# Cross-attention with two heads to a tile of 32 rows, maxima and sums in its free rows and columns, division by tokens, and routing in five parts

### What is the reference?

```python
def cross(x1, x2):                       # x1: (4, 512, 128), x2: (4, 77, 128); H = 16 heads of D = 8
    q = (x1 @ Wq.T).reshape(B, N, H, D).transpose(0, 2, 1, 3)
    k = (x2 @ Wk.T).reshape(B, M, H, D).transpose(0, 2, 1, 3)
    v = (x2 @ Wv.T).reshape(B, M, H, D).transpose(0, 2, 1, 3)
    q = layernorm(q, ln_g, ln_b)         # per head, over its 8 numbers
    k = layernorm(k, ln_g, ln_b)
    attn = softmax(einsum('bhnd,bhmd->bhnm', q, k))
    out = einsum('bhnm,bhmd->bhnd', attn, v).transpose(0, 2, 1, 3).reshape(B, N, C)
    return out @ Wp.T + bp
# then: logits = layernorm(x) @ gate_w.T ; top 2 of 8 experts by logits + lb_bias ;
# weights = sigmoid(logits) of those two, divided by their sum ; experts and a shared one, relu squared
```

### What was edited?

The heads of queries and keys lie two to a group of 32 rows, in two sets (`x_qT[f]` is 128 x 2 x 512). Rows 16 to 19 of each group are free. The negated maxima are written to such columns of `x_max`, and after the transposes VectorE adds the whole tile to `x_qT` (`x_shift`); the keys hold a 1 in the row that fits the head, so the one score matmul includes the maximum. The values have a column of ones, so the one weighted matmul includes the sum. The two sets of heads end in two banks; each is copied, transposed to tokens, divided by its sums (`x_norm`), transposed back and projected. A pair of heads of each set takes a probe matmul of 154 columns instead of one of 308 for four heads. The queries' transposes have twice as many tiles. `refine` and `head_multiply` of the last sequence's queries move within turn b = 1 from ahead of probe 2 to behind probe 6. The feed-forward part has five `relu` buffers instead of three, and routing is cut into five parts.

```diff
+        spaced = sb("spaced", [128, TB, 2, T])
 def x_probe_half(f, j):
     for i in range(2):
-        g = 2 * pair + i
-        rows = slice(g * XG * HD, (g + 1) * XG * HD)
-        ins = mm(psT[:, i, 0:XG * M], x_qT[rows, f, t * T:t * T + T],
-                 x_key[f][rows, g * XG:g * XG + XG, :].rearrange("p h j -> p (h j)"), start=True, stop=True)
+        ins = probe(psT[:, i, :], f, 2 * pair + i, t)
+def probe(to, f, g, t):
+    rows = slice(g * XG * HD, (g + 1) * XG * HD)
+    for i in range(2):
+        h = HH * i + 2 * g
+        ins = mm(to[:, i * 2 * M:(i + 1) * 2 * M], x_qT[f][rows, i, t * T:t * T + T],
+                 x_key[f][rows, h:h + 2, :].rearrange("p h j -> p (h j)"), start=True, stop=True)
 def x_scores(n):
     b, r = divmod(n, HQ)
     pe.wait_ge(xs_exp, n)
+    pe.wait_ge(x_shift_read, b + 1)
     for g in range(XG):
-        mm(psS[0:M, g, :], x_key[b][rows, g * XG + r, :], x_qT[rows, b, :], start=True, stop=False)
-    if r == 0:
-        pe.wait_ge(x_shift_read, b + 1)
-    for g in range(XG):
-        ins = mm(psS[0:M, g, :], cb["max_rows"][rows, r * M:r * M + M], x_shift[b % 2][rows, :],
-                 start=False, stop=True)
+        ins = mm(psS[0:M, g, :], x_key[b][rows, HH * (r // 2) + 2 * g + r % 2, :], x_qT[b][rows, r // 2, :],
+                 start=True, stop=True)
 def x_weigh(n):
-    for q in range(HQ):
-        mm(psM[32 * q:32 * q + 32, :], cb["sum_cols"][0:M, 32 * r:32 * r + 32], x_pT[n % 2][:, q, :],
-           start=(r == 0), stop=(r == HQ - 1))
-    for q in range(HQ):
-        ins = mm(psO[32 * q:32 * q + 32, :], V_now[0:M, b, HQ * q + r, :], x_pT[n % 2][:, q, :],
-                 start=(r == 0), stop=(r == HQ - 1))
+    if r == 0:
+        pe.wait_ge(x_normed[0], b)
+    if r == 2:
+        pe.wait_ge(x_added, b)
+    bank = (psO, psM)[r // 2]
+    for g in range(XG):
+        ins = mm(bank[32 * g:32 * g + 32, :], V_now[0:M, b, HH * (r // 2) + 2 * g + r % 2, :],
+                 x_pT[n % 2][:, g, :], start=(r % 2 == 0), stop=(r % 2 == 1))
+def x_by_tokens(b, i):                  # TensorE, four transposes for each set
+    pe.wait_ge(x_o_copied[i], b + 1)
+    for t in range(TB):
+        ins = nc.tensor.transpose((psO, psM)[i][:, t * T:t * T + T], x_o[i][:, t * T:t * T + T], ident)
+def x_back(b):                          # TensorE, four transposes for each sequence
+    for t in range(TB):
+        ins = nc.tensor.transpose(psM[:, t * T:t * T + T], x_out[:, t, :], ident)
+def x_shift(f):                         # VectorE; replaces ScalarE's copy_shift
+    dve.wait_ge(x_shift_ready, f + 1)
+    dve.wait_ge(x_probe_ready, probes(f + 1))
+    v.tensor_tensor(x_qT[f], psT[:, 1, :].unsqueeze(1).to_broadcast([128, 2, S]), x_qT[f], ALU.add)
-def x_inverse(b, part, parts=2):        # reciprocal of 128 x 256, twice a sequence
-def x_scale(b, parts=2):                # multiply of 128 x 512
+def x_norm(b, i):                       # VectorE, for each set
+    v.reciprocal(x_rec[i], bank[:, :, 2 * HD:2 * HD + 2])
+    for r in range(2):
+        ins = v.tensor_tensor(x_out[..., r, :], bank[:, :, r * HD:r * HD + HD], rec[:, :, :, r], ALU.mult)
 # VectorE's order of work in the turns of sequence b
-    if b == 1:
-        refine(stat, TB * H, B + 2 * B)
-        head_multiply(stage_flat, xc_flat, stat, 128, TB * H)
     ...
     x_max_half(b + 1, 6)
+    if b == 1:
+        refine(stat, TB * H, B + 2 * B)
+        dve.wait_ge(x_heads_ready, 1)
+        head_multiply(xc_flat, stat, 128)
     x_max_half(b + 1, 7)
     if b:
+        x_add(b - 1, psM[:])
+        dve.wait_ge(x_added, b)
+        ln_centre(b - 1)
     if more:
+        x_shift(b + 1)
+    x_norm(b, 0)
```

More of the change, by code:

```diff
@@ L126, in build @@
                   q_blk.rearrange("p a b c -> p (a b c)")[:, 0:XW], q_rel.rearrange("p a b c -> p (a b c)")[:, 0:XW])]
-        x_sum, x_oT = diag_flat[:, 0:S], diag_flat[:, S:2 * S]
+        odd_flat = pt_odd[:].rearrange("p a h i -> p (a h i)").rearrange("p (f s i) -> p f s i", f=2, s=2)
+        x_qT = [x_qT_early[:, 0], x_qT_early[:, 1], odd_flat[:, 0], odd_flat[:, 1]]
+        x_o = [diag_flat[:, i * S:(i + 1) * S] for i in range(2)]
+        x_oT, x_out = diag_flat[:, 2 * S:3 * S], diag_flat[:, 3 * S:4 * S].rearrange("p (t d) -> p t d", t=TB)
+        x_rec = [diag_flat[:, 4 * S + 32 * i:4 * S + 32 * i + 32] for i in range(2)]
         scratch = pt_even[:].rearrange("p a b c -> p (a b c)")
         names, at = {}, 0
-        for name, rows, width in (("scaled", 128, 1024), ("x_shift0", 128, 512), ("x_shift1", 128, 512), ("ctx", M, 512),
+        for name, rows, width in (("ctx", M, 512),
                                   ("ctxT", 128, B * M)):
@@ L197, in build @@
         xs_ready, xs_exp = sem("xs_ready"), sem("xs_exp")
-        x_weighted, x_sums_read, x_o_read = sem("x_weighted"), sem("x_sums_read"), sem("x_o_read")
-        x_rec_ready, x_o_scaled = sem("x_rec_ready"), sem("x_o_scaled")
+        x_weighted = sem("x_weighted")
+        x_o_copied = [sem("x_o_copied%d" % i) for i in range(2)]
+        x_t_ready = [sem("x_t_ready%d" % i) for i in range(2)]
+        x_normed = [sem("x_normed%d" % i) for i in range(2)]
+        x_rec_ready = sem("x_rec_ready")
+        x_back_ready, x_back_read = sem("x_back_ready"), sem("x_back_read")
         x_y_ready, x_added = sem("x_y_ready"), sem("x_added")
@@ L298, in probes, with pieces_of @@
             return TB + (f - 1) * 2 * TB if f else 0
-        KEY_PIECES = 2
+        KEY_PIECES = B
+        KEY_STEPS = (1, 3, 5, 6)
+        PIECES = 8
         def piece_at(f, i):
-            return KEY_PIECES + 6 * f + i
+            return KEY_PIECES + PIECES * f + i
+        def pieces_of(g, u):
+            b, n = divmod(g, TB)
+            if b == 0:
+                return []
+            return {(1, 6): [(b - 1, 0)], (2, 1): [(b - 1, 1)], (2, 3): [(b - 1, 2)], (2, 6): [(b - 1, 3)],
+                    **({(0, 6): [(b - 2, 4)], (1, 1): [(b - 2, 5)], (1, 2): [(b - 2, 6)], (1, 3): [(b - 2, 7)]}
+                       if b > 1 else {})}.get((n, u), [])
         block = stack.enter_context(nc.Block())
@@ L500, in copy_values @@
                 pool.wait_ge(psO_ready, PRO + BLOCKS)
-                for i in range(HQ):
+                nc.gpsimd.memset(V_now[0:M], 0.0).then_inc(x_v_ready, 1)
+                pool.wait_ge(x_v_ready, 1)
+                mine = V_now[0:M].rearrange("p t (q r) c -> p t q r c", r=2)
+                for i in range(2):
+                    nc.gpsimd.memset(mine[:, :, :, i, 2 * HD + i:2 * HD + i + 1], 1.0)
                     ins = nc.gpsimd.tensor_copy(
-                        V_now[0:M].rearrange("p t (q r) c -> p t q r c", r=HQ)[:, :, :, i, i * HD:i * HD + HD],
-                        ctx_v[:].rearrange("p (t q r d) -> p t q r d", t=B, r=HQ, d=HD)[:, :, :, i, :])
+                        mine[:, :, :, i, i * HD:i * HD + HD],
+                        ctx_v[:].rearrange("p (t q r d) -> p t q r d", t=B, r=2, d=HD)[:, :, :, i, :])
                 ins.then_inc(x_v_ready, 1)
@@ L566, in copy_units, with copy_keys @@
                     ins.then_inc(psT_read[k % 2], 1)
[L568 to L575, removed]
+            def copy_keys(b):
+                act.wait_ge(piece_ready, b + 1)
+                nc.scalar.activation(khT[:, :, b * M:b * M + M], psM[:, 256:256 + 2 * M].rearrange("p (s j) -> p s j", s=2),
+                                     ACT.Identity, scale=cb["ln_g"], bias=cb["k_b"]).then_inc(piece_read, 1)
             def copy_tokens_half(f, half):
@@ L586, in copy_queries_half, with copy_heads_tile @@
                                      ACT.Copy).then_inc(piece_read, 1)
[L588 to L592, removed]
+            def copy_heads_tile(f, t):
+                act.wait_ge(piece_ready, piece_at(f, 4 + t) + 1)
+                nc.scalar.activation(x_qT[f][:, :, t * T:t * T + T], psM[:, 256:512].rearrange("p (s i) -> p s i", s=2),
+                                     ACT.Identity, scale=cb["ln_g"], bias=cb["q_b"]).then_inc(piece_read, 1)
             for s in range(ALL_STEPS):
@@ L611, in _ @@
                     copy_inverses(g - 1)
[L612 to L625, removed]
+                if b == 0 and n == 3 and u in KEY_STEPS:
+                    copy_keys(KEY_STEPS.index(u))
+                for f, i in pieces_of(g, u):
+                    if i < 2:
+                        copy_tokens_half(f, i)
+                    elif i < 4:
+                        copy_queries_half(f, i - 2)
+                    else:
+                        copy_heads_tile(f, i - 4)
             copy_units(ALL_STEPS - 2)
@@ L736, in _ @@
                 if b == 0 and i == 1:
[L737 to L741, removed]
+                    copy_weights(1, psO[0:TB * E, 0:T])
+                if b == 0 and i == 3:
+                    copy_back(B - 1)
+                if b == 0 and i == 4:
+                    copy_front(2, psO[:])
+                if b == 0 and i == 6:
+                    exp_gate(2, psO[:, 0:TB * E])
```

(169 more changed lines are left out.)

229 lines of the change are left out of this document (109 added, 120 removed).

### What did one profiled run look like?

One profiled execution on the slowest core, in us unless ns is written; L12 is line 12 of the kernel. 1 busy time (PEld: TensorE's weight loads), 2 busy tenths in 40 slices (PEclk: granted clock), 3 DMA queues, 4 the chain that ended last, 5 costly groups with the idle time before them and its releaser, 6 DMA issues.

```text
span 537.9 us, 17203 instructions
## 1 busy us (share of the span) xinstructions
PE 470.3 (87%) x7364; PEld 266.5 (50%) x7364; DVE 348.5 (65%) x665; ACT 257.9 (48%) x774; POOL 168.4 (31%) x89
## 2 busy tenths in 40 slices
PE   0678999999999989999989997669598899998997
PEld 0444555656555546556455565323223243565665
DVE  4875786568866689756788665453345566837543
ACT  0225556655457554665464572033413344655553
POOL 6227382334513673323935106410700000001000
PEclk9989999999999999999999998688859899999999
DMA  8212000000000000000000000000000004222250
GB/s 284 58 44 62 24 2 22 24 22 20 7 23 22 4 21 24 22 2 24 2 22 4 2 2 4 0 0 1 1 1 1 1 1 158 87 79 80 110 176 22
DMA packets 17465, 19.71 MB, mean 37 GB/s; under 512 B 1659, under 2 KB 14575, under 8 KB 17263
## 3 DMA queue, kind: packets, MB, share of 16 engines
q1 hardware_dynamic: 17391, 18.63, 10.9%
HBM read 16.40 MB, written 2.16 MB: 34 GB/s over the span
## 4 chain that ended last, share of the span: by engine, by line
PE 66%; DVE 18%; ACT 6%; issue 4%; POOL 3%; DMA 2%; SPq 0%; DVEq 0%; ACTq 0%; POOLq 0%
PE psT L1328 13%; PE psS L1299 12%; PE psO L1268 8%; PE psS L1309 7%; DVE neg_max L964 4%; PE psT L1669 3%; PE psS L1520 3%; ACT prob L604 3%; PE psS L1652 3%; PE psS L1525 3%; POOL stat L408 3%; PE psM L1538 2%; PE psT L1494 2%; PE psO L1543 2%; DVE x_max L1068 2%
## 5 line engine op out<-in xcount | busy, mean ns | idle before, releaser
L604 ACT ACTIVATE prob<-psS,neg_max 128x208 f32<-128x208 f32 (+23 forms) x256 | 122.1, 482 | 119.9 <-DVE neg_max L964 119.7
L408 POOL TENSOR_TENSOR stat<-stat,pack_a_sb 128x4 f32<-128x4 f32 (+2 forms) x17 | 65.2, 3835 | 233.6 <-DVE stat L813 158.5
L964 DVE TENSOR_REDUCE neg_max<-psS 128x2 f32<-128x672 f32 (+23 forms) x128 | 92.0, 718 | 62.0 <-PE psS L1309 59.7
L1328 PE MATMUL psT<-pack_a_sb,prob 128*128 128x128 f32 (+4 forms) x640 | 101.3, 284 | 9.4 <-ACT pt_diag L565 5.4
L1328 PEld LDWEIGHTS psT<-pack_a_sb,prob 128*128 128x128 f32 (+4 forms) x640 | 63.0, 131 | 56.0 <-issue 28.1
L1299 PE MATMUL psS<-k_v,q_both 64*32 64x336 f32 (+23 forms) x2048 | 87.9, 400 | 2.8 <-ACT prob L604 1.6
L1309 PE MATMUL psS<-rel_shifted,q_both 36*32 36x268 f32 (+16 forms) x2048 | 71.1, 335 | 0.0
L440 POOL TENSOR_TENSOR q_both<-qT,pack_a_sb 128x1024 f32<-128x1024 f32 x16 | 31.5, 1970 | 85.0 <-PE psS L1309 78.5
L604 ACT ACTIVATION_READ_ACCUMULATOR prob<-psS,neg_max 128x1 f32 x256 | 50.4, 197 | 0.0
L670 ACT ACTIVATE prob<-psS 77x2048 f32<-77x2048 f32 x16 | 30.0, 1874 | 41.8 <-PE psS L1525 41.8
L1309 PEld LDWEIGHTS psS<-rel_shifted,q_both 36*32 36x32 f32 x2048 | 36.8, 108 | 24.7 <-issue 17.6
(11 more groups left out here) (167 smaller groups left out, 609.6 us busy)
## 6 DMA issues: line engine op xcount, KB each, us to landing
q_rep<-q_scratch SPq DMA_DIRECT2D x128, 32.0 KB
k_v<-w_scratch SPq DMA_DIRECT2D x8, 512.0 KB, 5.9
q_both<-w_scratch SPq DMA_DIRECT2D x8, 512.0 KB, 7.0
pack_b_sb<-pack_b_dram SPq DMA_DIRECT2D x1, 1859.0 KB, 10.4
X<-x_dram SPq DMA_DIRECT2D x4, 256.0 KB, 5.6
q_scratch<-qT SPq DMA_DIRECT2D x4, 256.0 KB, 2.0
out_dram<-X SPq DMA_DIRECT2D x4, 256.0 KB, 2.3
pack_a_sb<-pack_a_dram SPq DMA_DIRECT2D x1, 535.0 KB, 4.6
```

Source lines behind the costliest of these rows:

```text
L408: nc.gpsimd.tensor_tensor(st[:, 5, 0:groups], st[:, 2, 0:groups], ca["root"][0:parts, 0:groups], ALU.pow).then_inc(seeded, 1)
L604: ins = nc.scalar.activation(prob[:, s % 4, half, 0:wide], psS[:, 2 * (s % 2) + half, 0:wide], ACT.Exp, bias=neg_max[:, s % 2, half:half + 1],
L964: v.tensor_reduce(neg_max[:, s % 2], psS[:, 2 * (s % 2):2 * (s % 2) + 2, 0:wide], AX_X, ALU.max, negate=True).then_inc(max_ready, 1)
L1328: ins = nc.tensor.transpose(psT[0:w, k % 2, at:at + T], prob[:, s % 4, half, j * T:j * T + w], ident)
```

### How fast was the old version?

| | |
|---|---|
| median of 3 runs | 540.43 us (540.24 to 542.13) |
| profiled execution, its own time | 539.72 us |
| span of its trace | 537.9 us |
| mean granted clock of TensorE | 0.961 |
| TensorE busy | 470.3 us (87%) |
| VectorE busy | 348.5 us (65%) |
| ScalarE busy | 257.9 us (48%) |
| GpSimd busy | 168.4 us (31%) |

### Faster or slower?

New time over old: 0.968, so faster.

The changed kernel took 527.9 us, the median of four runs (520.79 to 529.55), beside 541.28 us for the kernel before, timed side by side: 2.5% less by the medians. Two of the four executions (528.79 and 529.55 us, at a mean granted clock of 0.935 and 0.939) count as slow, so the ratio of 0.968, with a 95% interval of 0.960 to 0.977, rests on the other two (520.79 and 527.02 us, at 0.954 and 0.945). Timed again beside the first experiments it took 523.1 us (519.39 to 525.97) against 540.9 us, a ratio of 0.969 (0.965 to 0.974). Its times spread over 10 us, those of the kernel before over 5. The first profile is of its longest execution (529.55 us).

What follows compares the result with a forecast made beforehand. TensorE was taken to bound the kernel from about 363 us to the feed-forward part. 540 less 12 (TensorE's net), 9 (wait and slow clock) and 2 (reciprocals), plus 7 (new wait), gave 524 us, range 514 to 535.

Steps and rivals of the forecast that it cites:

- The removed sets: Cross-attention's 16 turns each lose a set adding maxima (0.86 us) and a set of sums (0.99 us): 29.6 us less.
- TensorE bounds the kernel: From about 363 us to the feed-forward part TensorE sets the time, its chain broken there by two waits for VectorE.
- What was added on TensorE: Twelve more transposes a sequence cost 7.2 us, longer probes 6 us, wider probes and transposes under self-attention about 4 us.
- the step: A probe's four half-width matmuls, in pairs on the same rows, take three steps of 0.25 us: 24 x 0.25 = 6 us.
- The wider probes and the transposes of queries and keys: Under self-attention, the first sequence's wider probes and more transposes of queries and keys cost about 4 us.
- The wait for GpSimd's root: VectorE's wait behind the 10.54 us root, and TensorE's slow clock after it, go with the later refinement: about 9 us less.
- The small reciprocals: On VectorE, small reciprocals replace those of 1.73 us, but divisions and the shift cost about as much: 2 us less at most.
- What is given back: The next sequence's first scores wait for VectorE's shift, some 2.5 us for each of three sequences: about 7 us more.
- The other side: The copy-to-project chain could stall TensorE by 6 us a sequence and keep its clock low: near 545 us; slower, chance 0.07.

Runs made afterwards that it cites:

- the first experiments: Four kernels timed on one chip: the changed kernel again (523.1 us), and it with every set issued twice (534.0), refinement early (529.5), probe matmuls reordered (521.6).

### Why was the prediction right, and which of its terms were not?

The change made the kernel about 3% faster: 523.1 us against 540.9 (ratio 0.969), and 527.9 against 541.3 when it was first timed. Two parts of it make the whole gain. Halving the matmul sets of scores and weighted values (the maxima and the sums ride in rows and columns that were free) is worth 10.9 us: that is what issuing each set twice in the changed kernel cost. With the refinement early it is worth 13.1 us. Moving the refinement of the last sequence's queries behind five more maxima is worth 6.4 us, and 8.6 us with the sets doubled; in the kernel before, moved behind three more maxima with nothing else changed, it was worth 9.4 us. With both undone the kernel took 542.6 us beside 540.3 for the kernel before: the rest of the change costs 2.3 us net. The 13.1 and 8.6 compare times of two chips, on which the kernel before differed by 0.6 us. The 10.9 and 6.4 rest on four executions of the changed kernel; with its four earlier ones added they would be about 8.5 and 4.

The forecast of 524 us, faster, was right in its direction and its time, but partly by luck. It took 29.6 us off for the removed sets, and 10.9 came. It put 22.2 us net on all the rest but the moved refinement (17.2 for new transposes and probes, 7 for a new wait, less 2 for small reciprocals), and 2.3 came. The two errors, 19 and 20 us, cancelled. For the most part they have one root: work on TensorE, taken away or put in, was priced at its full duration.

- **The removed sets: too large.** The prediction took 32 sets at their full-clock time, 29.6 us. Issuing every set twice cost 10.9 us by the medians and 14.3 us between the two profiled spans (531.9 and 517.6). The step that failed is "TensorE bounds the kernel" from 363 us on, together with the full clock that the prices assume. From 363 us to the feed-forward part TensorE ran at 1.00 with the doubled sets and was idle for 5.2 of 91.7 us; without them it was granted 0.87 and was idle for 8.4 of 77.4 us. In the stretch of the first sequence six sets cost nothing, 31.29 us with them and 31.54 without: TensorE has idle time there, and its clock fell from 0.79 to 0.55 once they were gone. The same happened with the refinement early, 0.79 and 0.56. How much the idle time and how much the clock takes back was not separated. In the three other stretches 26 sets cost 13.8 us, 0.53 us each; in the fourth alone, where TensorE was busy for 25.3 of 25.5 us with them, 0.65 us each. The Trainium skill's page "TensorE: Matmul & The Clock Gate", Part 1, states that the granted clock follows how busy the array has been of late; 0.79 against 0.55 with and without the extra sets agrees.
- **What was added on TensorE: nearly the right durations, the wrong price.** Four transposes take 0.59 to 0.60 us at the full clock, as assumed, and a sequence has twelve more. A probe takes 0.73 us of the chain of waits where it took 0.52 (0.80 and 0.68 us in TensorE's timeline), so the step is 0.1 to 0.2 us and not 0.25; the 0.50 us that the prediction took for a probe of two matmuls was the mean of single matmul records at mixed clocks. The reason given, that two neighbours on the same rows overlap less, fell: with neighbours on different rows a probe still took 0.79 us. The wider probes and the transposes of queries and keys that fall under self-attention were put at about 4 us; the first transposes of maxima come 1.5 to 4.9 us later, by the traces of the kernels that have that part (346.1 to 348.3 us) and of two that don't (343.4 and 344.6). But with the sets doubled and the refinement early, the four stretches of cross-attention were only 1.1 us longer together than in the kernel before, where the prediction had 13 us for transposes and probes.
- **The wait for GpSimd's root: right.** The refinement needs GpSimd's inverse root of the heads' variances, one instruction of 10.54 us. Its wait and the slow clock behind it were put at 9 us, and measured 6.4 to 9.4. In the kernel before VectorE read no probe until the root and the refinement were done, TensorE stood idle for 5.43 us and then worked at the lower level, 1.2 GHz. With the refinement behind five more maxima VectorE has other work under the root, and the second sequence took 22.4 us (27.4 in another execution) instead of the 32.7 us of the changed kernel with the refinement early.
- **The small reciprocals: not measured alone.** They were put at 2 us at most. A reciprocal of 32 columns took 0.36 us instead of 1.73 for 256, and the shift 1.23 us; VectorE's busy time went from 348.5 to 343.8 us. What this is worth in the kernel's time is inside the 2.3 us net of the rest.
- **What is given back: overpriced.** The prediction had the next sequence's scores wait 2.5 us a sequence for the shift, behind an addition and four passes of layernorm, 7 us in all. At three of the four shifts VectorE stood idle for 0.77 to 1.27 us, waiting for the transposes of the maxima, so the passes ahead of them delayed nothing; at the fourth TensorE had other work throughout. Its probes waited for two of the shifts, by 0.9 us or less each, where in the kernel before they waited twice for ScalarE's copy, by 0.7 us.
- **The other side** (a long chain from copy to projection that stalls TensorE by 6 us a sequence, 545 us) did not come: the third and fourth sequence's stretches shortened to 21.4 and 19.0 us from 26.8 and 21.1.

In the feed-forward part 2.2 us were gained, for which the prediction had no term (77.2 us in every profile with the change, against 79.4). It has more `relu` buffers, routing in five parts, and of the last sequence's reciprocals one of 32 columns instead of four of 128; which of them does it was not tried.

### What carries over to other kernels?

Work taken from the busiest engine is worth its full time only in stretches in which that engine has no idle time and keeps its clock; price it stretch by stretch, by the busy time and the clock beside the length. The same holds for work that is added. Here 32 sets of 0.9 us were worth 11 us, and twelve new transposes a sequence and longer probes next to nothing. Look first for a slow instruction of another engine whose result is asked for at once: one 10.5 us root, used five maxima later, was worth 6.4 us against 10.9 for halving the matmuls, and needed no change of the data's layout. When several parts are made together, undo each one and both: here 523.1, 529.5, 534.0 and 542.6 us said that the two parts nearly add up (17.3 us one by one, 19.5 together) and that the rest brings no gain net.

### What did the runs show of the hardware?

- Fewer matmuls can bring a lower clock: the first sequence's stretch ran at 0.79 with six more sets of four matmuls and at 0.55 without, and took the same time; a second pair of kernels showed 0.79 and 0.56. The same program differed between executions by up to 10 us (519.39 to 529.55), with 0.88 and 0.74 as the granted clock under its second sequence.
- Four matmuls of 154 columns on two groups of rows took 0.79 to 0.80 us in TensorE's timeline in either order, where two of 308 columns took 0.68 us: the same columns, 0.1 us more.
- Four matmuls of 512 columns, each on 32 rows, took 0.86 us together at the full clock, where four of 512 columns on all 128 rows took 3.70 us (the line below, of the changed kernel's feed-forward part). The Trainium skill's page "TensorEngine Tiling (Array Packing)", Key Properties, states that different tiles can load weights and multiply in parallel; these times agree with it.

```profile
440.39 3.70 PE L1718 MATMUL psS<-qT,pack_b_sb 128*128 128x512 f32 x8
```
- GpSimd's power of 128 x 64 float32 values took 10.54 us, and of 128 x 4 values 1.01 us.
